# Quantised cross attention and a mixture of experts on one core: k, q and v of two or four tiles per VectorE instruction

## The chip, the core and the metric

The kernel runs on one core of one Trainium2 chip, as one program. The metric is the time of one execution on the device in microseconds (us). The engines are named as the profile names them: PE is TensorE, DVE is VectorE, ACT is ScalarE, POOL is GpSimd, SP is SyncE, which here only starts transfers (DMAs).

## What is computed

The input x has 2048 rows of 256 numbers, the context as many. Cut to what matters:

```python
q = (layernorm(x) @ Wq + bq) / 4                       # 16 heads of 16
k, v = ctx @ Wkv + bkv
q = round(q / s) * s,  s = max|q| / 127 per row and head
k = round(k / s) * s,  s = max|k| / 127 per row and head
v = round(v / s) * s,  s = max|v| / 127 per column, over all 2048 rows
attn = softmax(q @ k^T), rounded to 255 steps of the row's maximum
x1 = x + tanh(g) * ((attn @ v) @ Wp + bp)              # all 2048 rows attend to all 2048
out = x1 + tanh(g') * (two of eight experts + a shared one)(layernorm(x1))
```

The maxima of v run over all rows, so nothing can be multiplied by v before the whole context has been projected.

## The kernel before, in words

Rows are worked on in 16 tiles of 128. Each engine has its own list of instructions, written out by hand in program order, and runs it in that order; counting semaphores are the only link between the lists. So a wait holds back everything that stands behind it on the same engine.

**First stage.** It makes k and v of all 16 tiles, tile by tile. For each tile PE turns the context (`turn_ctx`, L934), ACT copies it back (L586), PE projects it to k and v in one step (`project`, L946 and L950; one semaphore tells that both are there), ACT stores v (L591). DVE then quantises k (`quantise_k`): it adds the bias out of PSUM (L752), takes the maximum per head (L756), makes the step (L757) and its reciprocal (L758), multiplies (L759) and rounds (L762), and it takes the maxima of v of this tile (`v_maxima`, L766). POOL multiplies the rounded k with its step again (`make_hat`, L430) and splits it into three bf16 parts (`split_k`, L442, L443, L444; the first part is made by ACT, `first_part`, L599). PE turns the parts (`turn_k`, L959), ACT copies them to SBUF (`store_k`, L606), into the buffers `q_swap`, and SP places them in `k_cols` with two transfers (`place_k`, L345). In between, DVE takes the moments of x in four portions (`statistics`, L742, L745), POOL makes the reciprocal deviations of each portion (`invert_deviations`, L423, L424), and q of tile 0 is made. After the last tile DVE rounds all of v (L812, L814). The first scores need all of k and the swapped halves of q of tile 0 (`swap_q`, L356), which SP starts as its last step of the stage.

**Attention.** For each tile there are 16 units, one for each head (U counts them over all tiles). A unit is: PE makes scores in two halves (`scores`, L1024), DVE copies each half from PSUM and keeps its maximum (`keep_half`, L830), POOL makes the bias of the exponential (L533), ACT takes the exponential (L660), SP starts two transposing transfers, PE multiplies with v three units later. In tile 0 the same units also carry the making of q of tiles 1 to 15, one tile per unit: POOL normalises x (`normalise_x`, L450), PE turns and projects (L971, L982), ACT copies (`copy_x`, L612), DVE makes the steps (`q_steps`, L778, L782, L784, L785), POOL scales (`scale_q`, L457, L458), DVE rounds (`round_q`, L791), PE turns (`turn_q`, L992), ACT stores (`store_q`, L617). From tile 1 on, the units carry the rest of the block for the tiles before: output projection, routing, experts.

## Time and profile before

| | us |
|---|---|
| median of 3 runs | 970.87 |
| lowest and highest run | 966.75, 977.07 |
| the profiled execution, its own time | 969.7 |
| span of its profile | 967.9 |
| first stage, up to the first scores | 0 to 80.96 |
| tile 0, from the first scores to its reciprocal of sums | 80.96 to 159.6 |
| tiles 1 to 15, to theirs | 159.6 to 918.4 |

The span runs from the first to the last instruction on an engine; some 2 us of the execution lie around it. The busy times of the page are averages over stages that have different limits, so a stage is read from its own stretch of the timelines. An instruction's duration can contain a wait inside the instruction, which the profile does not show as idle time; it shows as the same line with two durations.

### The profile page before, as it was taken

How to read it: one execution, taken by the hardware profiler on the slowest of the kernel's cores; microseconds unless marked ns; L12 is line 12 of the kernel's file. 1: busy time of each engine (PE TensorE's matmuls, PEld its weight loads, DVE VectorE, ACT ScalarE, POOL GpSimd, SP SyncE). 2: the span in 40 equal slices, each digit the busy share in tenths (PEclk: the TensorE clock that was granted, in tenths of full speed). 3: DMA queues.
4: the chain of work that ended last, by engine and by line, in shares of the span. 5: the costliest groups of instructions: out<-in, count | busy, mean ns of one | idle time of the engine just before them, and what ended most of it. 6: DMA issues, size and time to landing. Idle time of an engine off the chain costs nothing.

```text
span 967.9 us, 21313 instructions
## 1 busy us (share of the span) xinstructions
PE 859.5 (89%) x7504; PEld 507.1 (52%) x7504; DVE 793.9 (82%) x1531; ACT 731.8 (76%) x964; POOL 414.5 (43%) x877
## 2 busy tenths in 40 slices
PE   6754777899999999999999999999999999999978
PEld 5642454445555555554555555555555555555555
DVE  5995999898989888888888898979898988888611
ACT  3564778787978787888788888878787879787822
POOL 4994553343344343424343434344334334343442
PEclk9986887699999999999999999999999999999999
DMA  5953897999999999999999999999999999999910
GB/s 188 256 122 77 162 183 129 169 176 182 176 176 179 176 169 189 171 173 180 176 172 176 173 191 174 170 173 180 176 177 172 184 184 168 186 172 174 176 30 12
DMA packets 589211, 160.44 MB, mean 166 GB/s; under 512 B 576304, under 2 KB 588080, under 8 KB 589104
## 3 DMA queue, kind: packets, MB, share of 16 engines
q1 hardware_dynamic: 584448, 151.86, 90.5%
q10 hardware_dynamic: 4656, 7.22, 2.4%
q8 instruction: 60, 0.98, 0.4%
q14 instruction: 47, 0.39, 0.1%
HBM read 14.30 MB, written 2.10 MB: 17 GB/s over the span
## 4 chain that ended last, share of the span: by engine, by line
PE 52%; DVE 17%; DMA 13%; issue 8%; POOL 7%; ACT 2%; SPq 1%; DVEq 0%; POOLq 0%; ACTq 0%
DVE kept L830 12%; PE OB L1124 11%; PE X L1024 10%; PE OB L1041 9%; PE FG L1087 8%; PE FU L1095 7%; DMA turns<-early 7%; DMA turns<-ints 5%; PE FT L1111 2%; POOL ints L444 1%; POOL ints L443 1%; POOL turns L442 1%; PE FT L1059 1%; POOL turns L430 1%; ACT h_both L688 1%
## 5 line engine op out<-in xcount | busy, mean ns | idle before, releaser
L830 DVE CUSTOM_DVE_ANT_0 kept<-X,zero,mx 128x1024 f32<-128x1024 f32 x256 | 328.2, 1282 | 44.7 <-DVE mx L830 27.3
L830 DVE CUSTOM_DVE_ANT_0 kept<-X,zero 128x1024 f32<-128x1024 f32 x256 | 312.2, 1219 | 18.7 <-PE X L1024 11.0
L660 ACT ACTIVATE ints<-kept,bias,s_all 128x2048 uint16<-128x2048 f32 x128 | 268.2, 2095 | 48.4 <-POOL bias L533 44.9
L660 ACT ACTIVATE early<-kept,bias,s_all 128x2048 uint16<-128x2048 f32 x128 | 267.8, 2092 | 29.0 <-POOL bias L533 22.3
L533 POOL TENSOR_SCALAR bias<-mx,nsq_all 128x1 f32<-128x1 f32 x256 | 67.8, 265 | 388.5 <-DVE mx L830 383.9
L1024 PE MATMUL X<-k_cols,q_swap 64*128 64x512 bf16 x512 | 203.9, 399 | 28.8 <-DVE mx L830 28.4
L1024 PE MATMUL X<-k_cols,q_cols 64*128 64x512 bf16 x512 | 203.7, 399 | 26.8 <-DVE mx L830 20.4
L1041 PEld LDWEIGHTS OB<-v_rows,turns 128*128 128x128 f16 x4096 | 137.8, 96 | 142.3 <-issue 110.2
L1041 PE MATMUL OB<-v_rows,turns 128*128 128x16 bf16 x4096 | 183.5, 171 | 15.6 <-DMA turns<-early 10.5
L1124 PE MATMUL OB<-d_w,h_both 128*128 128x256 f32 (+1 forms) x544 | 153.7, 400 | 0.0
L1095 PE MATMUL FU<-gu_w,xn_t 128*128 128x352 f32 x384 | 138.1, 482 | 3.5 <-DVE h_both L886 3.5
L1087 PE MATMUL FG<-gu_w,xn_t 128*128 128x352 f32 x384 | 136.5, 478 | 0.0
L1024 PEld LDWEIGHTS X<-k_cols,q_swap 64*128 64x128 bf16 x512 | 47.4, 93 | 106.3 <-DVE mx L830 68.4
L1024 PEld LDWEIGHTS X<-k_cols,q_cols 64*128 64x128 bf16 x512 | 47.5, 93 | 105.2 <-DVE mx L830 57.7
L1124 PEld LDWEIGHTS OB<-d_w,h_both 128*128 128x128 f32 (+1 forms) x544 | 92.1, 191 | 8.9 <-issue 1.0
L528 POOL TENSOR_TENSOR gates_sb<-gates_sb 128x352 f32<-128x352 f32 x96 | 89.8, 935 | 8.0
L688 ACT ACTIVATE h_both<-FT 128x512 f32<-128x512 f32 (+1 forms) x80 | 42.4, 530 | 56.7 <-PE FT L1111 56.6
L886 DVE TENSOR_TENSOR h_both<-gates_sb,FU 128x352 f32<-128x352 f32 x96 | 49.8, 519 | 42.2 <-POOL gates_sb L528 30.0
L525 POOL TENSOR_SCALAR gates_sb<-gates_sb,small 128x176 f32<-128x176 f32 (+1 forms) x160 | 70.2, 444 | 33.0 <-ACT gates_sb L681 26.8
L1095 PEld LDWEIGHTS FU<-gu_w,xn_t 128*128 128x128 f32 x384 | 66.0, 191 | 29.0 <-DVE h_both L886 4.5
L1087 PEld LDWEIGHTS FG<-gu_w,xn_t 128*128 128x128 f32 x384 | 66.1, 191 | 21.1 <-issue 0.7
L680 ACT ACTIVATE gates_sb<-FG 128x352 f32<-128x352 f32 x96 | 42.8, 445 | 16.8 <-PE FG L1087 11.6
(131 smaller groups left out, 857.0 us busy)
## 6 DMA issues: line engine op xcount, KB each, us to landing
k_cols<-q_swap SPq DMA_DIRECT2D x32, 128.0 KB, 3.7
q_swap<-q_cols SPq DMA_DIRECT2D x32, 128.0 KB, 2.8
turns<-ints SPq DMA_TRANSPOSE x256, 3.3
turns<-early SPq DMA_TRANSPOSE x256, 3.4
gu_w<-in_w_gate ACTq DMA_DIRECT2D x4, 528.0 KB, 4.5
gu_w<-in_w_up ACTq DMA_DIRECT2D x4, 528.0 KB, 4.8
xr<-in_ctx SPq DMA_DIRECT2D x16, 128.0 KB, 4.3
h_both<-in_x ACTq DMA_DIRECT2D x4, 512.0 KB, 4.6
```

The source lines that it names most:

```text
L525: chain.inc(pool.tensor_scalar(th[:, a:b], th[:, a:b], 1.0, comb[:, e:e + 1], ALU.add, ALU.mult))
L528: pool.tensor_tensor(ga[:, :], th[:, :], gate[:, :], ALU.mult).then_inc(s_ga, 1)
L533: pool.tensor_scalar(bias[:, U % 4:U % 4 + 1], mx[:, U % 4, 1:2], nsq_all[:, U // HEADS, U % HEADS:U % HEADS + 1], LN255, ALU.mult, ALU.ad ...
L660: act.activation(E[U % 4][:, :], S[U % 2], ACT.Exp, bias=bias[:, U % 4:U % 4 + 1], scale=s_all[:, t, s:s + 1], accum_out=acc_all[:, t, s:s ...
L688: act.activation(h_cols[0:rows, a:b, :], FT[0:rows, 0:P * (b - a)].rearrange("p (b n) -> p b n", b=b - a), ACT.Copy).then_inc(s_hc, 1)
L830: dve.tensor_tensor_reduce(out=S[U % 2][:, HALF * half:HALF * (half + 1)], in0=X[half][:, :], in1=zero[:, :].broadcast_to([P, HALF]), scal ...
L886: dve.tensor_tensor(h_rows[:, CHUNK * c:CHUNK * (c + 1)], ga[:, :], FU[:, 0:CHUNK], ALU.mult).then_inc(s_h, 1)
L1024: last = pe.matmul(X[half][:, bass.ts(g, 512)], q, k_cols[rows, s, bass.ts(half, 512)], start=True, stop=True)
L1041: last = pe.matmul(OB[:, HD * s:HD * s + HD], PT[slot][:, k, :], v_rows[:, kt, HD * s:HD * s + HD], start=(s == 0 and half == 0 and k == 0 ...
L1087: last = pe.matmul(FG[:, 0:CHUNK], xn2_t[:, bass.ts(m, P)], gu_w[:, m, 0, CHUNK * c:CHUNK * (c + 1)], start=(m == 0), stop=(m == CH - 1))
L1095: last = pe.matmul(FU[:, 0:CHUNK], xn2_t[:, bass.ts(m, P)], gu_w[:, m, 1, CHUNK * c:CHUNK * (c + 1)], start=(m == 0), stop=(m == CH - 1))
L1124: pe.matmul(OB[:, C:2 * C], h_cols[0:w, k, :], d_w[0:w, k, :], start=(k == 0 and not real(n + 2)), stop=(k == BLOCKS - 1), skip_group_chec ...
```

## The change

k is quantised for two tiles per instruction (128x512 in place of 128x256), out of four regions of PSUM in place of two; the k projection has its own semaphore, `k_projected`. The maxima of v are taken for four tiles at once. The rounded k of two tiles has one buffer. POOL makes two `make_hat`, then on its next turn two `split_k`, and the steps behind them (`first_part`, `turn_k`, `store_k`, `place_k`) come one step later. ACT stores the turned k in `k_turn`, buffers of its own. With this, `swap_q(0)` no longer waits for the placed k, and stands before the last eight transfers of k in SP's list. q of tiles 1 to 15 is made in pairs for `q_steps` and `scale_q`, on even units, and rounded tile by tile, both on odd units; its turning and storing come one unit later. x is normalised in place.

```diff
-        xq_both = sb("xq_both", [P, 2, C], F32)
-        xq = [xq_both[:, u, :] for u in range(2)]
-        qf = xn2
...
+        qf = sb("qf", [P, 2, C], F32)
...
-        kf = carve(C)
-        k_int = [carve(C) for _ in range(2)]
+        kf = carve(2 * C)
+        k_int = carve(2 * C)
         k_hat = [carve(C) for _ in range(2)]
-        k_rest = carve(C)
+        k_rest = d_w[:, TILES, :]
...
         k_pad = [carve(2 * C).bitcast(BF16).rearrange("p (h r d) -> p h r d", h=HEADS, r=4) for _ in range(2)]
+        k_turn = [carve(2 * C).bitcast(BF16).rearrange("p (j n) -> p j n", j=PAIRS) for _ in range(2)]
...
-        v_amax_t = carve(CH * TILES).rearrange("p (t m) -> p t m", t=TILES)
+        v_amax_t = carve(CH * TILES // 4).rearrange("p (t m) -> p t m", m=CH)
...
+        def q_group(g):
+
+            return [0] if g == 0 else [n for n in (2 * g - 1, 2 * g) if n < TILES]
...
-                                 q_swap[u][64 * e:64 * e + 64, :, :]).then_inc(s_kd[u], 16)
+                                 k_turn[u][64 * e:64 * e + 64, :, :]).then_inc(s_kd[u], 16)
...
             def swap_q(t):
 
                 sp.wait_ge(s_qe, t + 1)
-                if t < 2:
-                    sp.wait_ge(s_kd[t], 32 * TILES // 2)
-                else:
+                if t >= 2:
...
-            for n in range(TILES + 3):
+            for n in range(TILES + 4):
                 if n + XRING < TILES:
                     tile_in(n + XRING)
-                if n >= 3:
-                    place_k(n - 3)
-            swap_q(0)
+                if n >= 4:
+                    place_k(n - 4)
+                if n == 15:
+                    swap_q(0)
...
                 u = n % 2
-                pool.wait_ge(s_ki, n + 1)
+                pool.wait_ge(s_ki, n // 2 + 1)
                 pool.tensor_tensor(k_hat[u].rearrange("p (h d) -> p h d", h=HEADS),
-                                   k_int[u].rearrange("p (h d) -> p h d", h=HEADS),
+                                   k_int[:, C * u:C * u + C].rearrange("p (h d) -> p h d", h=HEADS),
...
-                wait(pool, s_qxt, n - 1)
-                pool.tensor_scalar(xq[n % 2], x_all[:, n, :], mv[:, n, 0:1], rstd[:, n, :], ALU.subtract,
+                pool.tensor_scalar(x_all[:, n, :], x_all[:, n, :], mv[:, n, 0:1], rstd[:, n, :], ALU.subtract,
...
+            def scale_q(g):
+
+                tiles = q_group(g)
+                a, w = tiles[0], len(tiles)
+                pool.wait_ge(s_qm, g + 1)
+                heads = qf[:, 0:w, :].rearrange("p t (h d) -> p (t h) d", h=HEADS)
+                chain.inc(pool.tensor_scalar(nsq_all[:, a:a + w, :], s_all[:, a:a + w, 0:HEADS], -1.0, None, ALU.mult))
+                pool.tensor_tensor(heads, heads,
+                                   q_rstep[:, 0:w * HEADS].unsqueeze(2).broadcast_to([P, w * HEADS, HD]),
...
-            for n in range(TILES + 1):
-                if n < TILES:
+            for n in range(TILES + 2):
+                if n >= 2 and n % 2 == 0:
+                    split_k(n - 2)
+                    split_k(n - 1)
+                if n < TILES and n % 2 == 0:
                     make_hat(n)
-                if n >= 1:
-                    split_k(n - 1)
+                    make_hat(n + 1)
...
-                    if 1 <= HEADS * t + s - 2 < TILES:
-                        scale_q(HEADS * t + s - 2)
+                    if s % 2 == 0 and 1 <= (HEADS * t + s - 2) // 2 <= TILES // 2:
+                        scale_q((HEADS * t + s - 2) // 2)
...
-                act.activation(q_swap[u][:, :, :], OB[:, :].bitcast(BF16).rearrange(
+                act.activation(k_turn[u], OB[:, :].bitcast(BF16).rearrange(
...
-                if 1 <= n <= TILES:
-                    first_part(n - 1)
-                if n >= 3:
-                    store_k(n - 3)
+                if 2 <= n < TILES + 2:
+                    first_part(n - 2)
+                if n >= 4:
+                    store_k(n - 4)
...
-                    if 1 <= HEADS * t + s - 5 < TILES:
-                        store_q(HEADS * t + s - 5)
+                    if 1 <= HEADS * t + s - 6 < TILES:
+                        store_q(HEADS * t + s - 6)
...
+            def quantise_k(i):
+                dve.wait_ge(s_kj, 2 * i + 2)
+                wait(dve, s_ki, i)
+                dve.tensor_tensor(kf.rearrange("p (t c) -> p t c", t=2),
+                                  X[1][:, bass.ts(i % 2, 2 * C)].rearrange("p (t c) -> p t c", t=2),
+                                  b_k.unsqueeze(1).broadcast_to([P, 2, C]), ALU.add).then_inc(s_kb, 1)
+                dve.wait_ge(s_kb, i + 1)
+                heads = kf.rearrange("p (h d) -> p h d", h=2 * HEADS)
+                step = s_all[:, 2 * i:2 * i + 2, HEADS:2 * HEADS]
                 chain.step(dve.tensor_reduce(k_amax, heads, axis=AX.X, op=ALU.max, apply_absolute_value=True))
-                chain.step(dve.tensor_scalar(step, k_amax, 1.0 / 127.0, 1e-8, ALU.mult, ALU.max))
-                chain.step(dve.reciprocal(k_rstep, step))
-                chain.step(dve.tensor_tensor(heads, heads, k_rstep.unsqueeze(2).broadcast_to([P, HEADS, HD]),
+                chain.step(dve.tensor_scalar(step, k_amax.rearrange("p (t h) -> p t h", t=2), 1.0 / 127.0, 1e-8,
...
+                chain.step(dve.reciprocal(k_rstep.rearrange("p (t h) -> p t h", t=2), step))
+                chain.step(dve.tensor_tensor(heads, heads, k_rstep.unsqueeze(2).broadcast_to([P, 2 * HEADS, HD]),
...
+                wait(dve, s_kh, 2 * i)
+                dve.tensor_scalar(k_int, kf, ROUND, -ROUND, ALU.add, ALU.add).then_inc(s_ki, 1)
...
+            def v_maxima(i):
+                dve.wait_ge(s_vev, 4 * i + 4)
+                chain.inc(dve.tensor_reduce(v_amax_t[:, i, :], v_ch[:, :, bass.ts(i, 4 * P)], axis=AX.X, op=ALU.max,
...
+            def q_steps(g):
+                tiles = q_group(g)
+                a, w = tiles[0], len(tiles)
+                dve.wait_ge(s_qpj, tiles[-1] + 1)
+                wait(dve, s_qp, a)
+                bank = FU if g else FT
+                dve.tensor_tensor(qf[:, 0:w, :], bank[:, 0:w * C].rearrange("p (t c) -> p t c", t=w),
+                                  b_qs.unsqueeze(1).broadcast_to([P, w, C]), ALU.add).then_inc(s_qb, 1)
...
-                dve.wait_ge(s_qr, n + 1)
+                dve.wait_ge(s_qr, (n + 1) // 2 + 1)
                 wait(dve, s_qt, n - 1)
-                heads = qf[:, :].rearrange("p (h d) -> p h d", h=HEADS)
-                dve.tensor_scalar(q_pad[n % 2][:, :, 0:3, :], heads.unsqueeze(2).broadcast_to([P, HEADS, 3, HD]), ROUND,
-                                  -ROUND, ALU.add, ALU.add).then_inc(s_qp, 1)
+                heads = qf[:, (n + 1) % 2 if n else 0, :].rearrange("p (h d) -> p h d", h=HEADS)
+                dve.tensor_scalar(q_pad[n % 2][:, :, 0:3, :], heads.unsqueeze(2).broadcast_to([P, HEADS, 3, HD]),
+                                  ROUND, -ROUND, ALU.add, ALU.add).then_inc(s_qp, 1)
...
+            for i in range(TILES // 2):
+                quantise_k(i)
+                if i == 1:
                     scale_q_weights()
-                if n in (0, 2, 4, 6):
-                    statistics(n // 2)
...
+                if i < XPARTS:
+                    statistics(i)
+                if i % 2 == 1:
+                    v_maxima(i // 2)
+                if i == 4:
                     q_steps(0)
-                if n == 10:
+                if i == 5:
                     round_q(0)
 
...
-                    if 1 <= U - 4 < TILES:
-                        round_q(U - 4)
-                    if 1 <= U - 3 < TILES:
-                        q_steps(U - 3)
+                    if s % 2 == 1 and 1 <= HEADS * t + s - 4 < TILES:
+                        round_q(HEADS * t + s - 4)
+                    if s % 2 == 0 and 1 <= (HEADS * t + s - 2) // 2 <= TILES // 2:
+                        q_steps((HEADS * t + s - 2) // 2)
...
+                    if s % 2 == 1 and 1 <= HEADS * t + s - 3 < TILES:
+                        round_q(HEADS * t + s - 3)
...
-                wait(pe, s_kb, n - 1)
+                wait(pe, s_kb, n // 2 - 1)
+                pe.wait_ge(s_tc, n + 1)
+                at = 2 * C * (n // 2 % 2) + C * u
+                for m in range(CH):
+                    last = pe.matmul(X[1][:, at:at + C], turned[u][:, bass.ts(m, P)], w_k[:, m, :],
+                                     start=(m == 0), stop=(m == CH - 1))
+                last.then_inc(s_kj, 1)
                 wait(pe, s_vev, n - 1)
-                pe.wait_ge(s_tc, n + 1)
...
+                    last = pe.transpose(FT[:, bass.ts(m, P)], x_all[:, n, bass.ts(m, P)], id_f[:, :])
...
+                wait(pe, s_qb, (n + 1) // 2)
...
+                bank = FU[:, C * ((n + 1) % 2):C * ((n + 1) % 2) + C] if n else FT[:, 0:C]
...
-                if n >= 3:
-                    turn_k(n - 3)
+                if n >= 4:
+                    turn_k(n - 4)
...
-                    if 1 <= U - 4 < TILES:
-                        turn_q(U - 4)
+                    if 1 <= U - 5 < TILES:
+                        turn_q(U - 5)
```

The moves on two engines and in two places follow. First DVE's list at the start of the first stage, before (`turns` holds k in work, `s_all` the steps, `att` with BN rows the moments):

```order
L752 TENSOR_TENSOR turns<-X,early 128x256
L756 TENSOR_REDUCE att_t<-turns 128x16
L757 TENSOR_SCALAR s_all<-att_t 128x16
L758 RECIPROCAL att_t<-s_all 128x16
L759 TENSOR_TENSOR turns<-turns,att_t 128x256
L762 TENSOR_SCALAR turns<-turns 128x256
L766 TENSOR_REDUCE att<-d_w 128x2
L742 BN_STATS att<-h_both 128x6 x4
L745 BN_AGGR att<-att 128x2 x4
L752 TENSOR_TENSOR turns<-X,early 128x256
L756 TENSOR_REDUCE att_t<-turns 128x16
L757 TENSOR_SCALAR s_all<-att_t 128x16
```

and now:

```order
L758 TENSOR_TENSOR turns<-X,early 128x512
L764 TENSOR_REDUCE att_t<-turns 128x32
L765 TENSOR_SCALAR s_all<-att_t 128x2x16
L767 RECIPROCAL att_t<-s_all 128x32
L768 TENSOR_TENSOR turns<-turns,att_t 128x512
L771 TENSOR_SCALAR turns<-turns 128x512
L749 BN_STATS att<-h_both 128x6 x4
L752 BN_AGGR att<-att 128x2 x4
L758 TENSOR_TENSOR turns<-X,early 128x512
L764 TENSOR_REDUCE att_t<-turns 128x32
L765 TENSOR_SCALAR s_all<-att_t 128x2x16
L767 RECIPROCAL att_t<-s_all 128x32
```

The six instructions of a k come once for two tiles and are 512 wide; the moments of x come behind two tiles of k in place of one, and the maxima of v are gone from here (they stand once for four tiles).

POOL's list in the same stage, before, two tiles with a portion of deviations between them (`turns<-turns,s_all` is `make_hat`, the three rows behind it `split_k`, the `att` rows `invert_deviations`):

```order
L430 TENSOR_TENSOR turns<-turns,s_all 128x256
L442 TENSOR_TENSOR turns<-turns,ints 128x256
L443 TENSOR_TENSOR ints<-turns,ints 128x16x16
L444 TENSOR_TENSOR ints<-turns,ints 128x16x16
L423 TENSOR_SCALAR att<-att 128x4
L424 TENSOR_TENSOR att<-att,expo 128x4
L430 TENSOR_TENSOR turns<-turns,s_all 128x256
L442 TENSOR_TENSOR turns<-turns,ints 128x256
L443 TENSOR_TENSOR ints<-turns,ints 128x16x16
L444 TENSOR_TENSOR ints<-turns,ints 128x16x16
L430 TENSOR_TENSOR turns<-turns,s_all 128x256
L442 TENSOR_TENSOR turns<-turns,ints 128x256
```

and now, the same work of two tiles:

```order
L445 TENSOR_TENSOR d_w<-turns,ints 128x256
L446 TENSOR_TENSOR ints<-turns,ints 128x16x16
L447 TENSOR_TENSOR ints<-d_w,ints 128x16x16
L445 TENSOR_TENSOR d_w<-turns,ints 128x256
L446 TENSOR_TENSOR ints<-turns,ints 128x16x16
L447 TENSOR_TENSOR ints<-d_w,ints 128x16x16
L433 TENSOR_TENSOR turns<-turns,s_all 128x256 x2
L426 TENSOR_SCALAR att<-att 128x4
L427 TENSOR_TENSOR att<-att,expo 128x4
```

The two products stand together, behind the splits of the two tiles before, and the number and the width of POOL's instructions are the same.

DVE's list in attention tile 0, before, one unit and the start of the next (the ISA rows are `keep_half`, first with X's half 0, then with `mx` as input half 1; `xn` is q in work):

```order
L830 ISA kept,mx<-X,zero 128x1024
L830 ISA mx 128x1
L791 TENSOR_SCALAR q_pad<-xn 128x16x48
L778 TENSOR_TENSOR xn<-FU,gates_sb 128x256
L782 TENSOR_REDUCE att_t<-xn 128x16
L784 TENSOR_SCALAR s_all<-att_t 128x16
L785 RECIPROCAL att_t<-s_all 128x16
L830 ISA kept,mx<-X,zero,mx 128x1024
L830 ISA mx 128x1
L830 ISA kept,mx<-X,zero 128x1024
L830 ISA mx 128x1
L791 TENSOR_SCALAR xr<-xn 128x16x48
```

and now, two units:

```order
L789 TENSOR_TENSOR qf<-FU,gates_sb 128x512
L794 TENSOR_REDUCE att_t<-qf 128x32
L797 TENSOR_SCALAR s_all<-att_t 128x2x16
L799 RECIPROCAL att_t<-s_all 128x32
L845 ISA kept,mx<-X,zero,mx 128x1024
L845 ISA mx 128x1
L845 ISA kept,mx<-X,zero 128x1024
L845 ISA mx 128x1
L805 TENSOR_SCALAR xr<-qf 128x16x48
L845 ISA kept,mx<-X,zero,mx 128x1024
L845 ISA mx 128x1
L805 TENSOR_SCALAR q_pad<-qf 128x16x48
```

Four instructions of `q_steps`, 512 wide, serve two units; the roundings of both tiles stand in the second unit, before and behind its second `keep_half`.

## Rows read from the trace of the kernel before

**Rows 1.** Line L838, one reciprocal per attention tile: count, duration, first and last start.
```profile
L838 DVE RECIPROCAL small<-acc_all x16: 247/248/250, 159.6 to 918.4; 128x16 f32<-128x16 f32 x16
```

**Rows 2.** The page: TensorE's granted clock in 40 slices of the span.
```profile
PEclk9986887699999999999999999999999999999999
```

**Rows 3.** Timeline of POOL, one tile period: start us, us, instruction, [idle before].
```profile
59.81 0.62 POOL L430 TENSOR_TENSOR turns<-turns,s_all 128x256 f32<-128x256 f32 x1 [0.23 <-DVE turns L762]
...
62.72 0.62 POOL L430 TENSOR_TENSOR turns<-turns,s_all 128x256 f32<-128x256 f32 x1 [0.23 <-DVE turns L762]
```

**Rows 4.** Groups of POOL instructions, 10 to 75 us: busy us, mean ns | idle before.
```profile
L430 POOL TENSOR_TENSOR turns<-turns,s_all 128x256 f32<-128x256 f32 x16 | 10.0, 622 | 14.3 <-DVE turns L762 14.3
```

**Rows 5.** Timeline of POOL: the first product k_hat.
```profile
12.72 0.62 POOL L430 TENSOR_TENSOR turns<-turns,s_all 128x256 f32<-128x256 f32 x1 [7.75 <-DVE turns L762]
```

**Rows 6.** Timeline of DVE: one uncovered L762.
```profile
32.07 0.29 DVE L762 TENSOR_SCALAR turns<-turns 128x256 f32<-128x256 f32 x1
```

**Rows 7.** Groups of DVE instructions, 10 to 75 us.
```profile
L759 DVE TENSOR_TENSOR turns<-turns,att_t 128x256 f32<-128x256 f32 x16 | 9.0, 560 | 0.6
L762 DVE TENSOR_SCALAR turns<-turns 128x256 f32<-128x256 f32 x16 | 8.4, 528 | 0.6
...
L771 DVE TENSOR_SCALAR gates_sb<-gates_sb 128x512 f32<-128x512 f32 x1 | 0.4, 408 | 0.0
```

**Rows 8.** Timeline of DVE: one unit of the first attention tile.
```profile
116.83 0.56 DVE L791 TENSOR_SCALAR xr<-xn 128x768 bf16<-128x768 f32 x1
117.49 0.42 DVE L778 TENSOR_TENSOR xn<-FU,gates_sb 128x256 f32<-128x256 f32 x1
...
118.79 1.26 DVE L830 CUSTOM_DVE_ANT_0 kept<-X,zero,mx 128x1024 f32<-128x1024 f32 x1
...
121.12 0.56 DVE L791 TENSOR_SCALAR q_pad<-xn 128x768 bf16<-128x768 f32 x1
```

**Rows 9.** Timeline of PE: v of tile 1, right behind its k.
```profile
11.18 1.05 PE L950 MATMUL FU<-turns,early 128*128 128x128 f32 x8
```

**Rows 10.** Timeline of DVE at the start of the first stage.
```profile
10.37 0.42 DVE L752 TENSOR_TENSOR turns<-X,early 128x256 f32<-128x256 f32 x1 [10.37 <-PE FG L950]
...
12.78 1.40 DVE L742 BATCH_NORM_STATS2 att<-h_both 128x6 f32<-128x256 f32 x4
...
14.51 0.39 DVE L752 TENSOR_TENSOR turns<-X,early 128x256 f32<-128x256 f32 x1
```

**Rows 11.** Timeline of DVE: one rounding of q.
```profile
50.41 0.96 DVE L791 TENSOR_SCALAR q_pad<-xn 128x768 bf16<-128x768 f32 x1 [0.51 <-POOL xn L458]
```

**Rows 12.** Timeline of POOL, the same moment.
```profile
50.91 0.99 POOL L442 TENSOR_TENSOR turns<-turns,ints 128x256 f32<-128x256 f32 x1
51.86 0.67 POOL L443 TENSOR_TENSOR ints<-turns,ints 128x256 bf16<-128x256 f32 x1
```

**Rows 13.** Timeline of SP at the end of the first stage.
```profile
76.31 1.27 SPq L345 DMA_DIRECT2D k_cols<-q_swap  x2
77.69 1.28 SPq L356 DMA_DIRECT2D q_swap<-q_cols  x2
```

**Rows 14.** Timeline of PE: the first scores, and a q projection at 1.2 GHz.
```profile
80.96 0.58 PE L1024 MATMUL X<-k_cols,q_cols 64*128 64x512 bf16 x1 [5.74 <-DMA q_swap<-q_cols]
...
122.66 1.92 PE L982 MATMUL FU<-gates_sb,xn_t 128*128 128x256 f32 x4
```

**Rows 15.** Tile k_cols, 74 to 82 us: its two last transfers.
```profile
DMA to landing us min/median/max: 2.4/2.5/2.5
```

**Rows 16.** Timeline of DVE: the first q steps of this tile.
```profile
96.00 0.42 DVE L778 TENSOR_TENSOR xn<-FU,gates_sb 128x256 f32<-128x256 f32 x1 [0.39 <-PE FU L982]
```

**Rows 17.** Timeline of ACT in the first attention tile.
```profile
119.30 0.38 ACT L612 ACTIVATE xn_t<-FT 128x256 f32<-128x256 f32 x1 [0.91 <-PE FU L982]
```

**Rows 18.** Waits, 82 to 160 us: who waited for whom, us in total, times, longest.
```profile
DVE kept L830 <- ACT ints L660: 0.9, 1, 0.9
```

**Rows 19.** Waits, 12 to 74 us.
```profile
ACT ints L599 <- POOL turns L430: 20.3, 14, 3.2
```

68 lines of the change are left out of this document (19 added, 49 removed).

## The prediction

> **What bounds the kernel now.** I read the page's clock line and the starts of one line that occurs once per tile first, because they say where a change in the first stage and in tile 0 can show at all. Line L838 stands at the same place of every attention tile, and its first and last start are 759 us apart [rows 1], 50.6 us for each of tiles 1 to 15. The change touches nothing behind the first of these starts but two steps of the last q. The clock line [rows 2] is below 9 only in slices 3 to 8, up to 194 us. So what the change does to the moment 159.6 is what it does to the end, to within the noise of those 15 tiles.
>
> Up to 159.6 there are two stretches. For the first stage I read the groups of POOL and DVE and one period of each. POOL starts its product k_hat every 2.91 us and has been idle for 0.23 us before it, waiting for DVE's rounding [rows 3]; over the stage this idle time is 14.3 us, of which 7.75 lie before the first product [rows 4, 5], so 6.55 us are lost behind it. POOL is the pacer, with 2.68 us of its own work per tile, and DVE is just as long. The reader should see why DVE is so long: its rounding of 256 numbers takes 0.29 us where POOL is between instructions [rows 6] and 0.53 in the mean [rows 7]. The difference is a wait inside the instruction. For tile 0 I read DVE's timeline: a unit takes 4.29 us, L791 to L791 [rows 8], with no idle time, and 1.30 of it are the four steps of q, L778 to the next copy of scores. DVE bounds it.
>
> **First stage, term by term.** The changed POOL has the same instructions, of the same width, so its work doesn't fall; only its waits can. DVE's work for a pair falls by about a quarter (each one-input pass grows by 0.28 us for 256 more elements, by (1.26 - 0.42) / 768 from L830 and L778 [rows 8], and saves its second start), so it no longer keeps POOL waiting: minus 6.55 us. The single maximum of v for four tiles lies in DVE's slack and costs nothing; if that slack were gone it would come ahead of the next pair's k, at 1.2 us for 1024 elements. Against this:
>
> - A later start. DVE needs k of tile 1 too, which is there when PE turns to its v, at about 11.3 [rows 9], in place of 10.37 [rows 10]. From there to the first product it was 12.72 - 10.37 = 2.35 us [rows 5, 10]; three passes grow by 0.28 and the rounding by 0.12 (L771, 512 wide, 0.41 against 0.29 [rows 6, 7]), so 3.3. The product starts at 14.6: plus 1.9.
> - A new wait. POOL's reciprocal deviations stand behind the first two products and wait for DVE's moments, 1.73 us (12.78 to 14.51 [rows 10]) behind the rounding. Two products take 1.2: plus 0.5. Queued behind are the first two splits.
> - Holds. DVE's multiplication and rounding of a pair now fall into POOL's busy time. DVE's L791 was held up at 50.41 [rows 11], and the POOL instruction beside it took 0.99 in place of 0.67 [rows 12]: 0.32 us lost to an instruction that alone takes 0.56 [rows 8], a share of 0.57. The two wide instructions take 0.43 + 0.28 = 0.71 and 0.41 us, so POOL loses 0.57 x 1.12 = 0.64 per pair, 4.5 us for the seven pairs behind the first. Bounds: 0.23 per pair, if a wide rounding costs what a narrow one left open [rows 3], and 1.12, if POOL stands for both in full; 1.6 and 7.8 us. I take the 4.5, from the nearest row of a POOL instruction that is held.
>
> The Trainium skill, "SBUF — State Buffer", section "SBUF: two separate sides", says that DVE and POOL share one pair of ports as an exclusive lock, kept for a whole instruction, with the loser fully blocked, and it counts DVE instructions with two SBUF inputs among them. The trace agrees on the lock (0.29 becoming 0.53) and on the blocking only in part (0.32 lost of 0.56). By the rule's letter the stage would end 3.3 us later than by my share of 0.57, and the sum would be 969.1; the rule speaks against wide instructions on DVE.
>
> The sum for the stage is -6.55 + 1.9 + 0.5 + 4.5 = +0.4 us: POOL's last split ends as before, near 74. DVE's rounding of all v falls beside POOL's last splits in both kernels and changes nothing.
>
> **The hand-over to attention.** Before, SP starts the last two transfers of k at 76.31 and then the two of q at 77.69 [rows 13], and the scores start at 80.96, when the second has landed [rows 14]. Now q's are long done. The second k transfer starts at about 76.95 and lands 2.5 us later [rows 15], so scores start near 79.6: minus 1.35. The new buffers of the turned k save no wait by themselves; they only allow this order. The steps of k one place later cost nothing at the end, since PE, ACT and SP wait for POOL there.
>
> **Tile 0.** Four q steps for one tile are 1.30 us. For two they are 1.30 + 2 x 0.28 + 0.04 = 1.90, so a pair saves 0.70, seven pairs 4.9 us; the roundings remain, one per tile. The first q steps waited for PE at 96.00 [rows 16]; now they come a unit later, and the copy of the next half of the scores waits for its matmul instead, at 0.58 us for 1.2 GHz [rows 14] less what overlaps: plus 0.45. With a unit of 3.66 to 4.2 us the loop PE, ACT, PE comes close: ACT's copy of x waits for PE's q projection, 0.91 us [rows 17], the store of q and the next exponential are queued behind it, and DVE may not overwrite scores before that. At 1.2 GHz the projection takes 1.92 us [rows 14]. DVE lost 0.9 us once to a late exponential [rows 18]; I charge 1.5 us, three or four stalls of half a unit's gain. Its bounds are 0 and the whole 4.9.
>
> The sum: +0.4 - 1.35 - 4.9 + 0.45 + 1.5 = -3.9 us. From the profiled execution's 969.7 us this gives 965.8. The median of the runs is 1.2 higher, less than they differ among each other (10 us), so I say 966.
>
> **Rivals.**
>
> - Light holds (chance 0.22): the wide instructions slip into POOL's gaps, 1.6 in place of 4.5, and tile 0 has no stall: 965.8 - 2.9 - 1.5 = 961.4. For it: POOL's period [rows 3] hides most of the narrow multiplication already. Against it: the held instruction [rows 12].
> - Full holds (0.10): POOL stands still for the whole of both wide instructions, 0.71 and 0.41 us in every pair, 7.8 in place of 4.5: 969.1. Against it: POOL lost 0.32 us to an instruction of 0.56. The Trainium skill's page on the SBUF would have it so.
> - Tile 0 keeps its unit of 4.29 us (0.10), because ACT's copy, queued behind PE's projection, takes DVE's place as the bound: the 4.9 are gone and with them the 1.95 of the two terms that go with it, 965.8 + 4.9 - 1.95 = 968.8. For it: the 0.91 [rows 17]. Against: that is idle time of ACT, and the clock is high in most units.
> - Slower (0.08): the second split of each pair waits for ACT's first part, which now stands behind a store of k, a copy and a store of v for other tiles, and behind PE's projection for them. If this comes 2.5 us late in seven pairs, 965.8 + 17.5 = 983. It makes the kernel slower at all from 0.56 us per pair, by over 1% from 1.9. Against it: ACT waited for POOL at this very instruction, 20.3 us in 14 times [rows 19], 2.9 us of slack per pair.
> - The rest (0.45) is the forecast, and 0.05 something that I don't see, of either sign.
>
> **How the numbers follow.** About 1% is what a measurement of this kernel can tell from no change, 9.7 us, so faster begins below 961.2. The forecast's own range is 962 to 970. Light holds lie on the line of 961.2, half of them below it; with the noise of the forecast (15 tiles whose pace varies, runs 10 us apart) and half of the unseen, faster gets 0.26. Slower, above 980.6, needs the hand-off of the fourth rival or noise: 0.09. The rest is 0.65. The range reaches down past light holds and up past full holds and the stuck unit, with the spread of the runs: 958 to 973.
>
> **What would show it.** POOL's first product near 14.6 and its last split near 74.5; idle time before L430's counterpart near zero but POOL's splits and products longer than 0.67 us where DVE's wide ones lie (longest sum: right; all at 0.67: light holds; 1.1 per pair: full holds); first scores 2.5 us behind the issue of the last k transfer, with no q transfer between; units of tile 0 alternating near 4.2 and 3.7 us; the first L838 near 155.7; then 50.6 us per tile. I am wrong if POOL's splits wait for ACT, if the units of tile 0 stay at 4.29, or if tiles 1 to 15 change their pace.

## The result

The changed kernel takes 963.44 us in the median of 20 runs (960.44 to 970.43), the kernel before 969.34 (20 runs, 966.75 to 977.07). The ratio is 0.9943, with a 95% interval of 0.9925 to 0.996: faster by 0.4 to 0.75%, which is inside 1%. The profiled execution of the changed kernel took 967.8 us (span 966.0), near the top of its own runs, so the trace can show only 1.9 of the 5.9 us between the medians (967.8 against 969.7).

The counterpart of L838 [rows 1] is L853, and the clock line answers to [rows 2]. Both are lines of the page:

```profile
PEclk9996887699999999999999999999999999999999
...
L853 DVE RECIPROCAL small<-acc_all x16: 245/248/250, 157.0 to 915.7; 128x16 f32<-128x16 f32 x16
```

The marker stands at 157.0 (before: 159.6), and the 15 tiles behind it take 758.7 us (before: 758.8). That they agree to 0.1 us is partly chance: over nine traces of kernels that do nearly the same work behind the first marker (this one, before, and those of the table below that keep the transposition, with four_buffers) this stretch takes from 755.0 to 759.8 us. A single trace is therefore read up to the marker only. There the difference is 2.6 us, and two opposite things happen: the first scores start 2.5 us later (83.49 against 80.96), and tile 0, from there to the marker, is 5.1 us shorter (73.5 against 78.6).

**The first stage.** POOL in the changed kernel (timeline: start us, us, instruction, [idle before]; it answers to [rows 3, 5]):

```profile
15.56 1.20 POOL L433 TENSOR_TENSOR turns<-turns,s_all 128x256 f32<-128x256 f32 x2 [10.60 <-DVE turns L771]
17.20 0.24 POOL L426 TENSOR_SCALAR att<-att 128x4 f32<-128x4 f32 x1 [0.44 <-DVE att L752]
...
27.06 1.03 POOL L445 TENSOR_TENSOR d_w<-turns,ints 128x256 f32<-128x256 f32 x1
28.05 0.85 POOL L446 TENSOR_TENSOR ints<-turns,ints 128x256 bf16<-128x256 f32 x1
28.98 0.67 POOL L447 TENSOR_TENSOR ints<-d_w,ints 128x256 bf16<-128x256 f32 x1
...
45.14 0.67 POOL L445 TENSOR_TENSOR d_w<-turns,ints 128x256 f32<-128x256 f32 x1 [1.95 <-ACT ints L606]
52.05 0.93 POOL L445 TENSOR_TENSOR d_w<-turns,ints 128x256 f32<-128x256 f32 x1 [0.75 <-ACT ints L606]
56.68 0.67 POOL L445 TENSOR_TENSOR d_w<-turns,ints 128x256 f32<-128x256 f32 x1 [0.66 <-ACT ints L606]
61.01 0.67 POOL L445 TENSOR_TENSOR d_w<-turns,ints 128x256 f32<-128x256 f32 x1 [2.28 <-ACT ints L606]
...
77.15 0.67 POOL L447 TENSOR_TENSOR ints<-d_w,ints 128x256 bf16<-128x256 f32 x1
```

POOL waits for DVE once, before its first product, and no more behind it: the 6.55 us of idle time are gone. The splits beside DVE's wide instructions take 1.03 and 0.85 us in place of 0.67. DVE's instructions beside them are the multiplication and the rounding of a pair:
```profile
26.86 0.69 DVE L768 TENSOR_TENSOR turns<-turns,att_t 128x512 f32<-128x512 f32 x1
27.59 0.78 DVE L771 TENSOR_SCALAR turns<-turns 128x512 f32<-128x512 f32 x1
```

POOL's split starts 0.20 us behind the multiplication, when 0.49 us of it are left, and takes 0.36 us longer than alone. And POOL's splits wait for ACT, four times. The waits of 12 to 84 us (who waited for whom: us in total, times, longest) show what ACT waited for, and answer to [rows 19]:

```profile
DVE turns L758 <- PE X L963: 26.1, 6, 12.2
ACT ints L613 <- DMA k_cols<-ints: 10.9, 7, 2.8
POOL turns L433 <- DVE turns L771: 10.6, 1, 10.6
ACT ints L606 <- POOL turns L433: 8.8, 4, 3.1
POOL d_w L445 <- ACT ints L606: 5.6, 4, 2.3
```

L613 is ACT's store of the turned k. It may not overwrite its buffer before the transfer of two tiles back has landed, and the first part of the next split (L606) is queued behind it. ACT's timeline shows one instance:

```profile
42.84 1.02 ACT L613 ACTIVATE ints<-OB 128x1024 bf16<-128x1024 bf16 x1 [2.46 <-DMA k_cols<-ints]
43.01 0.34 ACTq L587 DMA_DIRECT2D gu_w<-in_w_gate  x1
43.77 0.38 ACT L593 ACTIVATE turns<-X 128x256 f32<-128x256 f32 x1
44.03 0.63 ACT L598 ACTIVATE d_w<-FU,b_v 128x128 f32<-128x128 f32 x2
44.64 0.42 ACT L606 ACTIVATE ints<-turns 128x256 bf16<-128x256 f32 x1
```

The wait of 2.46 us ends at 42.84, the first part ends at 45.06, and POOL's split starts at 45.14. In the kernel before, the same store waited for a transfer 0.8 us in all. The median transfer of k is no slower now: of those started between 22 and 60 us it lands after 4.9 us in both traces. What differs is the slowest, 8.5 us against 5.8.

**Start and hand-over.** DVE's first k sum waits for PE until 12.18 and its rounding is at 14.95 (DVE's timeline, to [rows 10]); the first scores on PE answer to [rows 14]:

```profile
12.18 0.69 DVE L758 TENSOR_TENSOR turns<-X,early 128x512 f32<-128x512 f32 x1 [12.18 <-PE X L963]
...
14.95 0.43 DVE L771 TENSOR_SCALAR turns<-turns 128x512 f32<-128x512 f32 x1
...
52.49 0.78 DVE L771 TENSOR_SCALAR turns<-turns 128x512 f32<-128x512 f32 x1
```
```profile
83.49 0.58 PE L1043 MATMUL X<-k_cols,q_cols 64*128 64x512 bf16 x1 [4.52 <-issue]
```

The rounding takes 0.43 us where POOL is idle and 0.78 beside POOL's work: DVE is held as well. The scores no longer wait for a transfer of q; they come 6.3 us behind the start of the last split, where it was 7.6 before (80.96 - 73.39).

**Tile 0.** DVE's timeline over one pair of units, and the stall at 139 us; it answers to [rows 8]:

```profile
101.88 0.69 DVE L789 TENSOR_TENSOR qf<-FU,gates_sb 128x512 f32<-128x512 f32 x1
102.60 0.69 DVE L794 TENSOR_REDUCE att_t<-qf 128x32 f32<-128x512 f32 x1
103.32 0.18 DVE L797 TENSOR_SCALAR s_all<-att_t 128x32 f32<-128x32 f32 x1
103.54 0.35 DVE L799 RECIPROCAL att_t<-s_all 128x32 f32<-128x32 f32 x1
103.81 1.19 DVE L845 CUSTOM_DVE_ANT_0 kept<-X,zero,mx 128x1024 f32<-128x1024 f32 x1
...
106.06 0.66 DVE L805 TENSOR_SCALAR xr<-qf 128x768 bf16<-128x768 f32 x1
106.64 1.27 DVE L845 CUSTOM_DVE_ANT_0 kept<-X,zero,mx 128x1024 f32<-128x1024 f32 x1
...
109.53 0.69 DVE L789 TENSOR_TENSOR qf<-FU,gates_sb 128x512 f32<-128x512 f32 x1
...
139.18 1.28 DVE L845 CUSTOM_DVE_ANT_0 kept<-X,zero,mx 128x1024 f32<-128x1024 f32 x1 [2.03 <-PE X L1043]
```

The four steps for two tiles take 1.93 us, and two units 7.65 (3.82 each, before 4.29). That is 0.93 us less for two units, and only 0.67 of it are the joined steps. The rest is behind the roundings: before, the first q step of the next tile writes the buffer that the rounding reads and starts 0.66 us behind the rounding's start (116.83 to 117.49 [rows 8]); now a copy of scores follows, 0.58 and 0.47 us behind.

The stall comes from PE:

```profile
135.11 0.38 PE L1060 MATMUL OB<-v_rows,turns 128*128 128x16 bf16 x8 [2.27 <-DMA turns<-ints]
136.58 1.91 PE L1001 MATMUL FU<-gates_sb,xn_t 128*128 128x256 f32 x4
138.43 0.60 PE L1043 MATMUL X<-k_cols,q_cols 64*128 64x512 bf16 x1
```

PE waits 2.27 us for transposed attention weights, and behind this wait its granted clock is 0.50 from 136 to 140 us, the 1.2 GHz level; the q projection takes 1.91 us in place of 1.03 and the scores 0.60 in place of 0.39. The scores stand behind the projection, and DVE waits 2.03 us for them and 0.71 for the turning of q.

### The profile page after: what moved, and what is told of

Read it like the earlier page. It is cut to its first block, busy times and chain, and to the rows that moved or that the text cites. A ratio compares the mean times of both kernels' runs of the same rounds, so it can differ in the third digit from the quotient of the medians.

```text
span 966.0 us, 21164 instructions
## 1 busy us (share of the span) xinstructions
PE 857.1 (89%) x7504; PEld 506.2 (52%) x7504; DVE 778.9 (81%) x1443; ACT 732.9 (76%) x964; POOL 412.1 (43%) x863
## 4 chain that ended last, share of the span: by engine, by line
PE 52%; DVE 18%; DMA 13%; issue 9%; POOL 4%; ACT 3%; SPq 1%; DVEq 0%; ACTq 0%; POOLq 0%
DVE kept L845 14%; PE OB L1143 12%; PE X L1043 11%; PE OB L1060 9%; PE FG L1106 8%; DMA turns<-early 8%; PE FU L1114 7%; DMA k_cols<-ints 3%; DMA turns<-ints 2%; PE FT L1130 2%; PE FT L1078 1%; ACT h_both L695 1%; PE FT L1095 1%; DVE mx L845 1%; PE FT L1088 1%
```

## What the traces say side by side

All times in us. "Calm" and "late" below stand for the two pictures that it shows: weights that land within 5 us or are not loaded in this stage, and weights that land later. "Weights land" is the median landing of the `w_up` loads within 22 to 52 us, "ACT for k" the sum of ACT's waits for a placed k. The runs in the table are those of the next section. In the four kernels of it whose name says plain_copy, and in before_late_weights, attention has a plain copy in place of the transposition, so their first markers compare only with each other.

| kernel | k | weights land | ACT for k | first product | last split | first scores | first marker |
|---|---|---|---|---|---|---|---|
| before | tile by tile | 4.8 | 0.8 | 12.72 | 73.39 | 80.96 | 159.6 |
| early_swap_alone | tile by tile | 4.5 | 0.7 | 12.47 | 73.14 | 79.47 | 157.2 |
| before_plain_copy | tile by tile | 6.4 | 10.7 | 12.93 | 76.08 | 83.64 | 161.2 |
| before_plain_copy2 | tile by tile | 6.3 | 12.6 | 13.20 | 76.58 | 84.11 | 161.7 |
| q_pairs_plain_copy | tile by tile | 6.5 | 10.6 | 13.10 | 77.03 | 84.61 | 155.3 |
| q_pairs_plain_copy2 | tile by tile | 6.6 | 11.0 | 12.49 | 75.91 | 83.48 | 154.4 |
| q_pairs_alone | tile by tile | 6.3 | 9.7 | 13.11 | 75.62 | 83.19 | 155.6 |
| q_pairs_early_swap | tile by tile | 6.3 | 11.8 | 13.13 | 76.00 | 82.34 | 157.3 |
| before_late_weights | tile by tile | moved | 0 | 13.15 | 73.81 | 81.39 | 159.0 |
| changed kernel | pairs | 6.7 | 10.9 | 15.56 | 77.15 | 83.49 | 157.0 |
| after_again | pairs | 7.3 | 10.7 | 16.15 | 77.86 | 84.20 | 157.9 |
| four_buffers | pairs | 7.0 | 0 | 15.25 | 75.36 | 81.98 | 155.7 |
| k_pairs_only | pairs | 6.1 | 10.6 | 16.38 | 77.08 | 83.42 | 161.3 |
| late_weights | pairs | moved | 0 | 16.02 | 73.23 | 79.57 | 156.6 |

## Experiments

A ratio is that of a kernel to the kernel before as run beside it (median 971.13 us beside after_again, four_buffers and k_pairs_only, 971.68 beside the others that are timed), with its 95% interval. It isn't the quotient of the two medians; here the two differ by up to 0.2%, about half the width of an interval.

**after_again**: the changed kernel once more, to see whether the waits come back.

> The changed kernel once more, for a second trace beside its own. Theory A (late landings): in the first stage ACT's store of the turned k waits for the transfers of k two tiles earlier, and POOL's second split of a pair stands behind it; this is tied to the landing times under the weight loads, so it comes back in every trace: POOL waits 4 to 7 us for ACT's first part and the last split ends at 76 to 79 us. Theory B (accident of one execution): the waits are mostly gone in a second trace, the last split ends near 74, and the median of the runs (5.9 us below before) is explained by it. Ratio to before 0.994.

Measured: 965.89 us (6 runs), ratio 0.9944 [0.9924, 0.9964]; POOL for ACT 5.7 us in 4 waits. The last split starts at 77.86. Theory A's numbers came; the waits are no accident of one trace.

**four_buffers**: the changed kernel with four buffers for the turned k.

```
         k_turn = [carve(2 * C)... for _ in range(2)]
+        k_turn += [kept[:, 1, 2 * C * i:2 * C * (i + 1)]... for i in range(2)]
...
-                g, u = n // (TILES // 2), n % 2
+                g, u = n // (TILES // 2), n % 4
```

> The changed kernel with four buffers for the turned k in place of two, so that a store waits for the transfer four tiles back. Theory A (late landings block ACT): ACT's wait of 10.9 us for placed k goes to under 1, POOL's wait of 5.6 us for the first part with it, the last split ends 4 to 5.5 us earlier, near 73, and the kernel is 4 us faster than the changed one: ratio to before 0.990. Theory C (order of ACT's list and PE's projection hold the first part, not the transfers): POOL still waits 4 us or more, no gain, ratio 0.994.

Measured: 965.54 us (12 runs), ratio 0.9953 [0.9928, 0.9979]. ACT's wait is gone, POOL's last split starts at 75.36, not near 73, and the first scores at 81.98, 1.5 us earlier than in the changed kernel. But the same late landings now stop PE, which waits for a ctx tile, and through it ACT and POOL. Waits of 12 to 84 us, and PE's timeline:

```profile
PE X L952 <- DMA xr<-in_ctx: 4.7, 3, 3.1
POOL d_w L446 <- ACT ints L607: 3.8, 2, 3.0
```
```profile
47.46 0.44 PE L952 MATMUL X<-id_f,xr 128*128 128x128 f32 x2 [3.08 <-DMA xr<-in_ctx]
```

The buffer was one place out of several at which late landings stop the stage; no gain over the changed kernel can be measured (the ratio of 0.990 did not come).

**k_pairs_only**: the changed kernel with q tile by tile (k in pairs, v maxima for four, own buffers and early swap stay).

```
-        qf = sb("qf", [P, 2, C], F32)
+        qf = sb("qf", [P, C], F32)
...
-                    if s % 2 == 0 and 1 <= (HEADS * t + s - 2) // 2 <= TILES // 2:
-                        q_steps((HEADS * t + s - 2) // 2)
+                    if 1 <= U - 3 < TILES:
+                        q_steps(U - 3)
```

> The changed kernel with q made tile by tile as before: the pairs of k, the maxima of v for four tiles, the own buffers and the early swap of q remain. If the two halves of the change add up, this one has the rest: by the prediction's sum -0.95 us (0.999), by the trace of the changed kernel, whose first scores come 2.5 us later than before, +2.5 us (1.003). If the medians (5.9 us apart) are told by the first stage too, it is -2 us (0.998).

Measured: 972.25 us (12 runs), ratio 1.0004 [0.9989, 1.0019]. This half with its early swap is worth nothing that can be measured (between 1.1 us gained and 1.8 lost), and the changed kernel's interval lies wholly below this one's.

**late_weights**: the gate/up weight loads moved out of the first stage.

```
-                if 4 <= n < 12:
-                    load_gate_up(n - 4)
...
+                    if t == 0 and s % 2 == 0:
+                        load_gate_up(s // 2)
```

> The changed kernel with one thing moved: ACT starts the eight gate/up weight loads in the even units of attention tile 0, and not beside ctx tiles 4 to 11. Nothing is left out. Theory A: the placed k land late (6 to 8 us behind their start instead of 2.5) because these loads fill the DMA engines, ACT's store waits for them (10.9 us over 7 waits), the first part of the odd tile stands behind the store on ACT, and POOL's second split of the pair waits for it (5.6 us over 4 waits). Then without the loads beside it: landings of placed k 2.5 to 3 us throughout, ACT for a placed k under 1 us in sum, POOL for ACT under 1, POOL's last split starts near 72 us (after: 77.2), the first scores' keep near 79 (after: 84.3). The time is then 3 to 5 us under that of the changed kernel if tile 0 takes the loads at no cost, ratio to the kernel before 0.990 to 0.992. Theory B: the waits come from the order of k in pairs itself (both tiles' integers come at one moment, and two transposes, two stores and two placed k stand behind one another). Then ACT still waits 7 us or more for a placed k, POOL 4 to 6 for ACT, last split 76 to 78, ratio 0.994. Either way tile 0 can lose to the loads what stage 1 gains, which the distance from the first keep to tile 0's reciprocal (73.5 us in the changed kernel) shows.

Measured: 968.55 us (12 runs, 962.74 to 975.68), ratio 0.9989 [0.9966, 1.0012]. In the first stage theory A holds: placed k land in 2.7 us (DMA issues, 22 to 52 us; the column behind the size is the median to landing), ACT waits for none, POOL for ACT 0.9 us, and the last split starts 3.9 us earlier.

```profile
k_cols<-ints SPq DMA_DIRECT2D x16, 128.0 KB, 2.7
```
```profile
73.23 0.67 POOL L447 TENSOR_TENSOR ints<-d_w,ints 128x256 bf16<-128x256 f32 x1
```

The time does not follow: by the ratios (0.9989 against 0.9943) it is 4.5 us above the changed kernel's, with their noise 1.7 to 7.3. By the medians, each against its own kernel before, it is 2.8. The trace accounts for a part: tile 0 takes 77.0 us from first scores to marker in place of 73.5, which gives back 3.5 of the 3.9 us. There the loads share the queues with the transposition of the attention weights, whose `ints` half lands in 4.9 us in place of 3.2. The profiled execution is the fastest of the twelve and reaches the marker 0.4 us before the changed kernel, so the trace doesn't show where the rest is lost.

**q_pairs_alone, early_swap_alone, q_pairs_early_swap**: the kernel before with one or two parts of the change, on one chip. q_pairs_alone takes `qf`, `q_group`, `q_steps`, `scale_q`, `project_q` and their places from the changed kernel, and x is normalised in place, since the copies of x and the wider `qf` don't both fit in SBUF. early_swap_alone is:

```
+        k_turn = [carve(2 * C)... for _ in range(2)]
...
-            swap_q(0)
+                if n == 15:
+                    swap_q(0)
```

> The kernel before with one half of the change: q of tiles 1 to 15 is projected, scaled and rounded in pairs within attention tile 0, x is normalised in place; stage 1 is as before (k tile by tile, v maxima tile by tile, k staged in the q buffers, so the swap of q(0) stays behind the last placed k). Theory A (only q in pairs gains; k in pairs gives back what it saves): the ratio to the kernel before is 0.994 to 0.996, first scores within 0.5 us of before's 80.96, tile 0's reciprocal at 159.6 - 3.8 - 1.3 = 154.5 within 1 us, and the time is equal to the changed kernel's within 0.2% or 1 us better. Theory B (the halves help each other: the pairs of q only fit because k has its own buffers, or because the first stage ends otherwise): the ratio is 0.998 or more and tile 0 lasts over 76 us from its first keep.

> The kernel before with the smallest part of the change alone: k is staged in own buffers, and the swap of q(0) starts at ctx tile 15 instead of behind the last placed k. Nothing else differs. My working gave this 1.35 us: the first scores come at 79.6 instead of 80.96, and all behind it moves by that; ratio 0.9986. Rival: the first scores wait for the last placed k anyway, or q(0) lands in its shadow, and they stay within 0.3 us of 80.96; ratio 1.000 within 0.001. The timed ratio can hardly tell these two apart, the start of the first scores can.

> The kernel before with q in pairs and k staged in own buffers with the early swap of q(0), without k in pairs and without v maxima for four tiles: the change with its costly half left out. If the terms add up: -3.8 in tile 0 and -1.3 ahead of it, some 5.1 us in all, ratio 0.9945; if q in pairs is worth what the timed changed kernel shows (0.9943 with a first stage 1.2 us later), then 0.992 to 0.993 and this beats the changed kernel by 1.5 to 2.5 us. Rival: the early swap brings nothing, ratio that of q in pairs alone (0.994 to 0.996).

Measured, 12 runs each: q_pairs_alone 967.71 us, ratio 0.997 [0.9944, 0.9996]; early_swap_alone 968.46, 0.9985 [0.9962, 1.0008]; both together 965.51, 0.9942 [0.9916, 0.9968]. The early swap shows in the trace as forecast: scores at 79.47 in place of 80.96, 6.3 us behind the start of the last split in place of 7.6. But 0.25 of the 1.49 us are an earlier start of POOL; the hand-over itself is 1.2 us shorter (7.57 to 6.33). Both parts together reach the changed kernel's 0.9943 without k in pairs, and don't beat it: the 0.992 to 0.993 expected of a change without its costly half did not come.

q_pairs_alone is timed between its two theories. Its tile 0 takes 72.4 us, so the gain there needs neither the pairs of k nor the own buffers; but its first scores come at 83.19, not within 0.5 of 80.96. This is the surprise: its last split starts at 75.62. Up to POOL's normalisation of x it has the same instructions in the same order as the kernel before, k tile by tile, and yet ACT waited 9.7 us for placed k.

**before_plain_copy, before_plain_copy2, q_pairs_plain_copy, q_pairs_plain_copy2**: is this bound to q_pairs_alone, or can the kernel before have it too? There is only one trace of the kernel before itself. The only edit to the two kernels stands in attention, where a plain copy takes the place of the transposition of the attention weights; this makes another output, so only the stretch up to the scores is compared with kernels that transpose:

```
-                sp.dma_start_transpose(PT[slot][:, :, :], ...
+                sp.dma_start(PT[slot][:, :, :], ...
```

> The kernel before, with the transposition of the attention weights by DMA left out: a plain copy of the same size stands in its place, so its output is another and its attention stage is not to be compared. Its first stage, up to the first scores near 81 us, is that of the kernel before on every engine, and only that is read. The question: q pairs alone has the same instructions as the kernel before up to there, and yet its gate/up weights landed 5.2 to 6.3 us behind their start (before: 4.5 to 4.8), ACT waited 9.7 us over 7 waits for a placed k (before: 0.8 over 2), and POOL's last split began at 75.62 (before: 73.39). Theory C (it is a matter of the single execution, which any kernel can meet): among the two profiles of this kernel and the two of q pairs alone in the same form, at least one stands on the other side than its program's first profile (ACT's wait above 5 us here, or under 2 us there). Theory D (tied to the program): both profiles of this one have under 2 us of that wait and the last split at 73.4 within 0.5.

> The same kernel as the first of this call, profiled again, plain copy in place of the transposition by DMA, first stage alone read. Under D ACT's wait for a placed k stays under 2 us and the last split at 73.4 within 0.5; under C it can be 8 us or more with the last split near 75.5.

> The kernel with q pairs alone, with a plain copy in place of the transposition of the attention weights by DMA, as in the run beside it; only its first stage is read. Theory D: ACT waits for a placed k 8 to 12 us, weights land 5 to 6.5 us behind their start, the last split begins at 75.6 within 0.6. Theory C: either picture can come, the other one being ACT's wait under 2 us and the last split at 73.4 to 73.8.

> The same kernel as the second of this call, profiled again, plain copy in place of the transposition by DMA, first stage alone read. Under D ACT's wait for a placed k is 8 to 12 us again and the last split near 75.6; under C it can be under 2 us with the last split at 73.4 to 73.8.

Measured: with the first stage of the kernel before, ACT waited 10.7 and 12.6 us for placed k and the last split started at 76.08 and 76.58; with that of q_pairs_alone ACT waited 10.6 and 11.0 us, last splits at 77.03 and 75.91. The waits of 12 to 84 us, the kernel before first, then the first and the second run of its form with the plain copy:

```profile
ACT q_swap L606 <- DMA k_cols<-q_swap: 0.8, 2, 0.4
```
```profile
ACT q_swap L606 <- DMA k_cols<-q_swap: 10.7, 8, 2.2
```
```profile
ACT q_swap L606 <- DMA k_cols<-q_swap: 12.6, 8, 2.4
```

And the landing of the loads beside them (DMA issues of 22 to 52 us), the kernel before and then its form with the plain copy:

```profile
gu_w<-in_w_gate ACTq DMA_DIRECT2D x4, 528.0 KB, 4.5
gu_w<-in_w_up ACTq DMA_DIRECT2D x4, 528.0 KB, 4.8
k_cols<-q_swap SPq DMA_DIRECT2D x16, 128.0 KB, 5.0
```
```profile
gu_w<-in_w_gate ACTq DMA_DIRECT2D x4, 528.0 KB, 6.6
k_cols<-q_swap SPq DMA_DIRECT2D x14, 128.0 KB, 5.8
gu_w<-in_w_up ACTq DMA_DIRECT2D x3, 528.0 KB, 6.4
```

So the order of the first stage doesn't decide it: k tile by tile meets the late landings too. early_swap_alone and q_pairs_early_swap say the same, without the plain copy and on one chip: their first stages have the same steps up to where POOL normalises x, and one is calm (weights land in 4.5 us, last split at 73.14), the other late (6.3 us, 76.00). Theory D in its form "bound to the first stage's program" falls. That the single execution decides, theory C, is consistent with these rows but not shown: no program was seen with both pictures (each repeated one had the same twice), and the plain copies are programs of their own. The plain copies all ran on another chip than these two, and no kernel is known to have been traced on both. What decides stays open.

What it costs is readable. Where transfers land late, the last split of k tile by tile starts at 76.2 in the mean of six traces (75.62 to 77.03), 2.7 us behind the calm ones (73.39, 73.14 and, below, 73.81). Here the way is ACT's store, PE's transposes behind it and its projections, for which DVE waits; in this form POOL waited for DVE 16.7 to 18.1 us in place of 14.3.

**before_late_weights**: k tile by tile in calm, against late_weights.

> The kernel before with the eight gate/up weight loads started in the even units of attention tile 0 instead of beside ctx tiles 4 to 11, and with a plain copy in place of the transposition of the attention weights by DMA (left out, so its output is another); only its first stage, k tile by tile, is read. It stands against the changed kernel with the same loads moved (k for pairs; POOL's last split from 73.23, first scores 79.57 with the early swap). With the loads beside it, k tile by tile ended its splits at 76.08 and 76.58 in the two profiles where transfers landed late, and at 73.39 where they did not. If the pairs are worth nothing to the first stage in calm, as my sum had it within half a microsecond, the last split begins at 73.0 to 73.5 here. If the late landings cost both forms alike, then the calm value is 76.3 - (77.4 - 73.2) = 72.1. ACT waits under 1 us for a placed k and gate/up loads have no part in it either way; placed k land in 2.4 to 3 us.

Measured: last split at 73.81, placed k land in 2.5 us:

```profile
73.81 0.67 POOL L444 TENSOR_TENSOR ints<-turns,ints 128x256 bf16<-128x256 f32 x1
```

The calm value of 72.1 by equal cost is refuted; the 73.0 to 73.5 of the other theory was 0.3 us too low. k in pairs is 0.6 us ahead in calm (73.23; one trace each, while POOL's first product alone starts anywhere from 15.25 to 16.38 us in the traces of pairs, and from 12.47 to 13.20 in the others), and 1.2 us behind where transfers land late (77.4 in the mean of three traces against 76.2): late landings cost the pairs 4.1 us and the single tiles 2.4. Counted from the first product to the last split, which leaves the start out, it is 4.1 and 2.5 (57.21 to 61.3, 60.66 to 63.2). That the pairs have less slack because the integers of two tiles come at one moment and the first part of the second stands behind a store on ACT fits POOL's waits for ACT, which the single tiles have only up to 0.3 us; no run separates the two reasons.

## Why the prediction was right, and where it was not

The range, 958 to 973, and the likeliest case, within 1%, held. The median gained 5.9 us (interval 3.9 to 7.3) where the sum said 3.9. That the forecast was so near is in part luck: in the trace the first stage ends its splits 3.8 us later (73.39 to 77.15) where the sum had 0.4, and a better tile 0 and the spread of the runs made up for it. In the sum's own terms this stage was, in the trace, -6.55 for POOL's idle time, +2.8 for the start, +0.4 for the moments, +5.6 for waits that the sum had at nothing, and the rest, about +1.4, for holds. Point by point:

- **Idle time of POOL, -6.55: right.** POOL waits for DVE only before its first product. The wait for moments was forecast at 0.5 and is 0.44.
- **Later start, +1.9: too small.** The first product is at 15.56, 2.8 us later. From DVE's first sum to it I had 3.3 us and it is 3.38. The error is the moment at which k of tile 1 is ready, 12.18 and not 11.3.
- **Holds, +4.5: too large.** Between the two calm kernels, last split less first product is 57.21 us for pairs (73.23 - 16.02) and 60.66 for single tiles (73.81 - 13.15). Of the idle time 6.6 us are gone (14.8 - 8.2 of its waits for DVE), 0.4 and 0.9 us of waits for moments and ACT are new; that leaves 57.21 - 60.66 + 6.6 - 0.4 - 0.9 = 1.85 us for holds, 0.26 per pair in the mean. POOL's splits themselves are 1.6 us longer in sum (38.4 against 36.8). This is the light bound. In calm the stage is worth -0.6 us, where my sum had +0.4. By the Trainium skill, "SBUF — State Buffer", section "SBUF: two separate sides", the one that starts second is blocked until the first has finished. My 1.12 us a pair took POOL for the loser each time, and from the first moment; the trace has a quarter of that. The rows of 26.86 to 28.05 show why it is less: POOL started 0.20 us behind the multiplication and lost 0.36, no more than was left of it, and at the rounding DVE lost too (0.78 in place of 0.43). This is no evidence against the page's lock, only against my reading of its price.
- **The fourth rival's wait came, smaller and for a reason that I had not named.** I said: I am wrong if POOL's splits wait for ACT. They do, 5.6 us in four waits instead of 17.5 in seven. I had weighed ACT's 2.9 us of slack per pair [rows 19] against PE's and ACT's own work, and looked at the landing of k only at the end of the stage, where it is 2.5 us [rows 15]. In the middle the median is 4.9 us in both kernels, and in the changed one the slowest takes 8.5; two buffers don't bear that without a wait. The end of the last split was forecast at 74 to 74.5 and is 77.8.
- **Hand-over, -1.35: right.** It is 1.2 us between last split and first scores (7.57 to 6.34), and the same in early_swap_alone's trace (7.57 to 6.33); its timed ratio of 0.9985 is 1.5 us, though with an interval that holds zero. That it pays in k_pairs_only for what k in pairs loses would fit that ratio of 1.0004; it isn't shown.
- **Tile 0, -4.9 + 0.45 + 1.5: right in kind, a little small.** The joined steps of a pair save 0.67 us (forecast 0.70), and the shorter way behind the roundings, which I had not seen, another 0.26. In the trace tile 0 is 5.1 us shorter; 1.3 of it only moved, since the last q steps now stand behind the marker, so 3.8 against my 2.95. My sign for the marker, 155.7, had forgotten this move. Added stalls are there (1.03 us at 98.82, 2.03 at 139.18 and 0.71 behind it), but the large one begins with something that I had not named: PE's wait of 2.27 us for transposed weights, behind which it runs at 1.2 GHz, and only then the projection of 1.9 us that I had in the sum. With the plain copy in place of the transposition neither stands there: the clock is 1.00 from 128 to 140 us in both traces of that form, DVE waits nowhere behind 103 us for more than 0.35, and q in pairs shortens tile 0 by 6.8 us (77.6 to 70.8 in the mean of two traces each), 5.5 without what moved. Timed, the q half is worth 0.30% alone (q_pairs_alone), 0.43% on top of the early swap (0.9985 to 0.9942) and 0.60% on top of k in pairs (1.0004 to 0.9944): 2.9 to 5.8 us. Each of the three is known to 0.25 to 0.35% only; all three are clear of zero, and they don't differ from each other beyond that. This is where the measured gain comes from.
- **Tiles 1 to 15 keep their pace: right**, 758.7 against 758.8 us, within a spread of 4.8 us between traces.

In the first stage the holds were too large and the start and the wait for ACT too small, so the misses had opposite signs. The profile of the changed kernel has its first stage 2.5 us longer than my comparison has it because the profile of the kernel before was calm; against the traces of the same first stage with late landings (first scores at 83.64 and 84.11) it is none the worse, and against k tile by tile with the early swap (82.34) 1.2 us worse. How often the timed runs of the kernel before are calm isn't known. If they mostly are not, that accounts for the 2 us by which the medians differ more than my sum; this is argued, not shown. The spread of the 15 tiles behind the marker, 755.0 to 759.8 us from trace to trace, could account for as much.

## What to carry to other kernels

Take the landing time of a transfer that hands a buffer back from the stretch in which the queues are fullest, not from the end of the stage, and set it against the slack of the engine that waits; a change that batches work can use up this slack first. Before you explain a wait that is new in a trace, look whether a kernel with the same instructions there can have it too: one profile of before and one of after can differ in how fast transfers land. Combining the small steps of several tiles into one instruction pays by its starts where the engine is the bound for the whole stretch (tile 0), and nothing that could be measured where another engine sets the pace (first stage). Before you read a gain of a few us from the total of one trace, see how far a stretch that the change doesn't touch varies between traces; here that was 4.8 us, nearly as much as the gain of 5.9.
